# Another order of work in the first round of a mixture-of-experts stage, on four engines

## The edit

Only round 0 is touched. Each engine's list gets another order. `SPLIT` becomes (2, 6, 11, 12, 14), so GpSimd sums five units instead of four. ScalarE takes the keys and high halves ahead of reads of the queries; GpSimd takes several sums later and the normalisation's powers last; TensorE puts the transposes of the normalised rows behind unit 15; the loads of the second weights come before those of two Toeplitz matrices. VectorE still makes the low halves of units 0 and 1 and now also waits by a semaphore for the low half before; so does GpSimd's cut.

```diff
-    SPLIT = (2, 6, 9, 13)
+    SPLIT = (2, 6, 11, 12, 14)
...
         load_c(0)
+        load_dn(0, 0)
+        load_dn(0, 1)
         load_t(0, 1)
-        load_dn(0, 0)
-        load_t(0, 2)
-        load_dn(0, 1)
         load_gu(0, 0)
-        load_t(0, 3)
         load_gu(0, 1)
         load_x(1)
+        load_t(0, 2)
+        load_t(0, 3)
...
         def cut_kv(q, u):
             pool.wait_ge(kvhi_done, u + 1)
+            pool.wait_ge(kvlo_done, START + u)
...
-        pairs(0, 0)
-        first_pow(0)
-        pairs(0, 1)
         nc.gpsimd.memset(w[:], 0.0).then_inc(pool_step, 1)
...
+        pairs(0, 0)
+        pairs(0, 1)
+        first_pow(0)
+        cut_dn(0, 0)
         pairs(0, 2)
-        first_pow(1)
         pairs(0, 3)
         cut_kv(0, 2)
+        first_pow(1)
+        pairs(0, 4)
         cut_kv(0, 3)
-        pairs(0, 4)
...
-        add_terms(0, 13)
+        add_terms(0, 12)
+        first_nat_pow(0)
+        first_nat_pow(1)
+        add_terms(0, 14)
+        cut_gu(0, 0)
+        cut_gu(0, 1)
         first_nat_pow(2)
+        first_nat_pow(3)
         pairs(1, 0)
...
         keys(0, 0)
         cut_t(0, 0)
+        setup()
+        cut_dn(0, 0)
+        cut_kv(0, 0)
+        cut_kv(0, 1)
         first_norm_x(0)
-        cut_kv(0, 0)
-        first_read_q(0)
-        cut_kv(0, 1)
-        for j in range(1, TJ):
-            first_norm_x(j)
-        setup()
-        first_read_q(1)
         cut_kv(0, 2)
         cut_t(0, 1)
+        cut_kv(0, 3)
+        keys(0, 1)
+        first_read_q(0)
+        first_norm_x(1)
+        cut_kv(0, 4)
+        first_norm_x(2)
+        first_norm_x(3)
+        cut_kv(0, 5)
+        cut_kv(0, 6)
+        first_read_q(1)
+        cut_kv(0, 7)
+        keys(0, 2)
         first_read_q(2)
-        cut_kv(0, 3)
-        first_read_q(3)
-        keys(0, 1)
...
         add_skip(0, 0)
         first_stats(0)
+        cut_t(0, 0)
         first_stats(1)
+        cut_kv(0, 0)
+        cut_kv(0, 1)
         first_shift(0)
-        cut_t(0, 0)
-        cut_kv(0, 0)
...
-        first_turn_q(0)
         unit(0, 0)
         unit(0, 1)
+        first_turn_q(0)
+        unit(0, 2)
+        unit(0, 3)
         first_turn_q(1)
-        unit(0, 2)
         first_turn_q(2)
-        unit(0, 3)
-        first_turn_q(3)
         unit(0, 4)
...
+        first_turn_x3(1)
+        unit(0, 14)
+        unit(0, 15)
+        first_turn_x3(2)
+        first_turn_xn(0)
+        first_turn_x3(3)
+        first_turn_xn(1)
-        unit(0, 14)
-        first_turn_x3(2)
-        unit(0, 15)
         first_turn_xn(2)
-        first_turn_x3(3)
         first_turn_xn(3)
         logits(0)
```

More of the change, by code:

```diff
@@ L1520, in _ @@
         cut_kv(0, 5)
-        add_terms(0, 2)
         pairs(0, 6)
@@ L1524, in _ @@
         cut_kv(0, 6)
+        add_terms(0, 2)
+        pairs(0, 8)
         cut_kv(0, 7)
-        pairs(0, 8)
-        first_nat_pow(0)
         pairs(0, 9)
         cut_kv(0, 8)
-        add_terms(0, 6)
         cut_kv(0, 9)
@@ L1534, in _ @@
         cut_kv(0, 10)
+        add_terms(0, 6)
         cut_kv(0, 11)
         pairs(0, 12)
-        add_terms(0, 9)
-        first_nat_pow(1)
         pairs(0, 13)
@@ L1543, in _ @@
         pairs(0, 15)
+        add_terms(0, 11)
         cut_kv(0, 14)
         cut_kv(0, 15)
-        add_terms(0, 13)
+        add_terms(0, 12)
[4 more added lines that the diff above has]
+        cut_gu(0, 1)
         first_nat_pow(2)
+        first_nat_pow(3)
         pairs(1, 0)
-        cut_gu(0, 0)
+        cut_dn(0, 1)
         pairs(1, 1)
[L1551 to L1554, removed]
         conv_pow(1)
@@ L1885, in _ @@
         cut_t(0, 0)
+        setup()
+        cut_dn(0, 0)
+        cut_kv(0, 0)
+        cut_kv(0, 1)
         first_norm_x(0)
-        cut_kv(0, 0)
-        first_read_q(0)
-        cut_kv(0, 1)
-        for j in range(1, TJ):
-            first_norm_x(j)
-        setup()
-        first_read_q(1)
         cut_kv(0, 2)
         cut_t(0, 1)
-        first_read_q(2)
-        cut_kv(0, 3)
-        first_read_q(3)
-        keys(0, 1)
-        for u in range(4, 7):
-            cut_kv(0, u)
+        cut_kv(0, 3)
[10 more added lines that the diff above has]
+        keys(0, 2)
+        first_read_q(2)
         cut_t(0, 2)
-        keys(0, 2)
-        cut_dn(0, 0)
-        cut_kv(0, 7)
         cut_kv(0, 8)
-        first_norm_nat(0)
         cut_kv(0, 9)
         cut_kv(0, 10)
-        first_cut_xn(0)
+        first_read_q(3)
         cut_kv(0, 11)
         keys(0, 3)
+        cut_kv(0, 12)
+        cut_kv(0, 13)
         cut_t(0, 3)
-        cut_kv(0, 12)
+        cut_kv(0, 14)
+        cut_kv(0, 15)
+        keys(1, 0)
+        first_norm_nat(0)
         first_norm_nat(1)
-        cut_kv(0, 13)
-        cut_kv(0, 14)
+        cut_gu(0, 0)
+        cut_gu(0, 1)
+        first_cut_xn(0)
         first_cut_xn(1)
[L1919 to L1922, removed]
         first_norm_nat(2)
-        cut_gu(0, 0)
         first_cut_xn(2)
-        cut_gu(0, 1)
         first_norm_nat(3)
         first_cut_xn(3)
+        cut_kv(1, 0)
+        cut_dn(0, 1)
         cut_t(1, 0)
@@ L2288, in cut_kv @@
             dve.wait_ge(kvhi_done, CHD * KT * q + u + 1)
+            if q == 0:
+                dve.wait_ge(kvlo_done, START + u)
             nc.vector.tensor_tensor(pair_slot(q, u // KT, u % KT, True), kv_raw[:, u % 2], f32(pair_slot(q, u // KT, u % KT, False)),
@@ L2446, in _ @@
         first_stats(0)
+        cut_t(0, 0)
         first_stats(1)
+        cut_kv(0, 0)
+        cut_kv(0, 1)
         first_shift(0)
-        cut_t(0, 0)
-        cut_kv(0, 0)
+        add_skip(0, 1)
         first_stats(2)
         first_stats(3)
[L2453 to L2456, removed]
         cut_t(0, 1)
         setup()
+        first_shift(1)
+        multiply(0, 0)
         add_terms(0, 0)
         multiply(0, 1)
+        add_terms(0, 1)
         multiply(0, 2)
-        add_terms(0, 1)
-        add_skip(0, 2)
         multiply(0, 3)
@@ L2466, in _ @@
         multiply(0, 4)
+        add_skip(0, 2)
         add_terms(0, 4)
-        cut_t(0, 2)
-        first_add_x3(0)
-        first_nat_stats(0)
         multiply(0, 5)
@@ L2473, in _ @@
         add_terms(0, 5)
-        first_nat_shift(0)
+        cut_t(0, 2)
         multiply(0, 7)
         add_terms(0, 7)
+        multiply(0, 8)
+        add_terms(0, 8)
+        multiply(0, 9)
+        add_terms(0, 9)
         add_skip(0, 3)
-        multiply(0, 8)
-        first_cut_xn(0)
-        add_terms(0, 8)
+        multiply(0, 10)
         cut_t(0, 3)
[L2482 to L2485, removed]
+        multiply(0, 11)
         add_terms(0, 10)
-        first_nat_shift(1)
-        multiply(0, 11)
-        add_terms(0, 11)
+        first_add_x3(0)
+        first_nat_stats(0)
         multiply(0, 12)
         multiply(0, 13)
-        first_cut_xn(1)
[L2493 to L2502, removed]
+        first_add_x3(1)
+        add_terms(0, 13)
+        first_nat_stats(1)
+        multiply(0, 14)
+        first_nat_shift(0)
+        first_nat_shift(1)
+        multiply(0, 15)
+        first_add_x3(2)
+        add_terms(0, 15)
+        first_cut_xn(0)
+        first_nat_stats(2)
+        first_add_x3(3)
+        first_nat_shift(2)
+        first_cut_xn(1)
         first_nat_stats(3)
@@ L2505, in _ @@
         norm_stats(1)
+        first_cut_xn(2)
         first_cut_xn(3)
@@ L3012, in _ @@
         unit(0, 7)
+        first_turn_q(3)
         unit(0, 8)
-        first_turn_xn(0)
         unit(0, 9)
         unit(0, 10)
-        first_turn_x3(1)
         unit(0, 11)
```

## The computation

```python
kv = jnp.einsum('bhil,bhjl->bijhl', k_, v_)          # keys = values = the context
y = jnp.fft.irfft(jnp.fft.rfft(kv, n=2*L) * kernel_f, n=2*L)[..., :L]
out = y + kv * D[None, None, None, :, None]
out = jnp.einsum('bijhl,bhil->bjhl', out, q_)        # q_ = layernorm(x)
x = x + jnp.tanh(g_xattn[1]) * out
x = x + jnp.tanh(g_ffn[1]) * moe(layernorm(x))       # 6 routed experts and a shared one
```

## Baseline

| what | value |
|---|---|
| median of three runs | 2023.9 us |
| profiled execution, its time | 2022.18 us |
| profiled execution, its span | 2020.3 us |
| mean granted TensorE clock | 0.972 |
| TensorE (PE) busy | 1908.6 us, 94% |
| VectorE (DVE) busy | 1487.2 us, 74% |
| GpSimd (POOL) busy | 1021.3 us, 51% |
| ScalarE (ACT) busy | 994.1 us, 49% |

### Its profile

The page is one execution under the profiler, slowest core; times in us unless marked ns, Lnnn a source line. Parts: engine busy times, 40 slices in busy tenths (PEclk is TensorE's granted clock), DMA queues, the critical chain, the costliest instruction groups (busy, mean ns, idle before and its releaser), DMA issues.

```text
span 2020.3 us, 27306 instructions
## 1 busy us (share of the span) xinstructions
PE 1908.6 (94%) x9892; PEld 1553.9 (77%) x9922; DVE 1487.2 (74%) x2247; ACT 994.1 (49%) x1426; POOL 1021.3 (51%) x791
## 2 busy tenths in 40 slices
PE   6999769999997559999999999999999999999999
PEld 5888756666653558888888888888888888888887
DVE  5777569888885586976886886886886787688323
ACT  4447557776764225336336336435533533633532
POOL 1110144444431475665756666566565666675564
PEclk9999889999999669999999999999999999999999
DMA  5866415566646113324233243341432413421432
GB/s 203 314 240 230 177 48 136 148 162 172 150 110 135 57 36 116 95 90 150 73 108 129 84 130 97 98 136 58 152 110 69 157 63 120 146 76 59 142 100 68
DMA packets 170637, 249.72 MB, mean 124 GB/s; under 512 B 91880, under 2 KB 93288, under 8 KB 164232
## 3 DMA queue, kind: packets, MB, share of 16 engines
q1 hardware_dynamic: 170216, 247.88, 39.7%
q10 hardware_dynamic: 288, 0.10, 0.0%
HBM read 193.15 MB, written 33.69 MB: 112 GB/s over the span
## 4 chain that ended last, share of the span: by engine, by line
PE 63%; POOL 2%; issue 1%; DVE 1%; ACT 0%; DVEq 0%; POOLq 0%; ACTq 0%
PE e_ps_out L54 6%; PE e_ps_out L56 6%; PE e_ps_out L55 6%; PE e_ps_u L54 6%; PE e_ps_u L55 6%; PE e_ps_u L56 6%; PE e_ps_g L55 4%; PE e_ps_g L56 4%; PE e_ps_g L54 4%; PE e_ps_m L54 4%; PE e_ps_m L56 4%; PE e_ps_m L55 4%; PE e_ps_m L2898 1%; PE e_ps_m L2970 1%; PE e_ps_m L2959 1%
## 5 line engine op out<-in xcount | busy, mean ns | idle before, releaser
L1437 POOL TENSOR_TENSOR e_gu_lo<-e_gu_raw,e_gu_hi 128x1024 fp32r<-128x1024 f32 (+1 forms) x128 | 278.3, 2177 | 182.9 <-ACT e_gu_hi L1756 182.4
L2326 DVE TENSOR_REDUCE e_x3T<-e_zp 128x128 f32<-128x1024 f32 x124 | 257.0, 2073 | 1.2
L1442 POOL TENSOR_TENSOR e_dn_lo<-e_dn_raw,e_dn_hi 128x512 fp32r<-128x512 f32 x128 | 179.5, 1403 | 96.8 <-ACT e_dn_hi L1762 95.9
L1449 POOL TENSOR_TENSOR gate_held<-e_sg,e_wb 128x512 f32<-128x512 f32 x96 | 137.3, 1430 | 129.3 <-ACT e_sg L1770 88.8
L54 PE MATMUL e_ps_u<-e_xn_hi,e_gu_hi 128*128 128x512 f32 x512 | 201.8, 394 | 0.0
L54 PE MATMUL e_ps_out<-e_dn_hi,e_hd_hi 128*128 128x512 f32 x512 | 201.7, 394 | 0.0
L55 PE MATMUL e_ps_u<-e_xn_lo,e_gu_hi 128*128 128x512 f32 x512 | 199.8, 390 | 0.0
L56 PE MATMUL e_ps_u<-e_xn_hi,e_gu_lo 128*128 128x512 f32 x512 | 199.7, 390 | 0.0
L55 PE MATMUL e_ps_out<-e_dn_lo,e_hd_hi 128*128 128x512 f32 x512 | 199.5, 390 | 0.0
L56 PE MATMUL e_ps_out<-e_dn_hi,e_hd_lo 128*128 128x512 f32 x512 | 199.5, 390 | 0.0
L2242 DVE TENSOR_TENSOR e_hd_lo<-gate_held,e_hd_hi 128x512 fp32r<-128x512 f32 x128 | 148.5, 1161 | 67.2 <-ACT e_hd_hi L1786 66.9
(11 more groups left out here) (338 smaller groups left out, 5007.2 us busy)
## 6 DMA issues: line engine op xcount, KB each, us to landing
e_gu_raw<-in_mgu SPq DMA_DIRECT2D x96, 512.0 KB, 3.8
e_dn_raw<-in_md SPq DMA_DIRECT2D x128, 256.0 KB, 2.9
e_wb<-wts SPq DMA_DIRECT2D x8, 1536.0 KB, 7.7
c<-in_ctxT SPq DMA_DIRECT2D x8, 1024.0 KB, 7.2
raw_w<-in_w1T SPq DMA_DIRECT2D x8, 1024.0 KB, 4.8
x_held<-in_w2T SPq DMA_DIRECT2D x8, 1024.0 KB, 7.4
gates<-gate_held SPq DMA_DIRECT2D x8, 1024.0 KB, 5.5
vals<-o SPq DMA_DIRECT2D x8, 1024.0 KB, 5.1
```

The lines of the kernel that those rows point to most:

```text
L1437: nc.gpsimd.tensor_tensor(gu_lo[:, s % 2, a], gu_raw[:, s % 2, a], f32(gu_hi[:, s % 2, a]), ALU.subtract).then_inc(gulo_done, 1)
L1442: nc.gpsimd.tensor_tensor(dn_lo[:, s % 2], dn_raw[:, s % 2], f32(dn_hi[:, s % 2]), ALU.subtract).then_inc(dnlo_done, 1)
L1449: nc.gpsimd.tensor_tensor(sgw[:], sg[:], wb[:, (s - SHARED) // 2], ALU.mult).then_inc(sgw_done, 1)
L2326: nc.vector.tensor_reduce(x3T[:, lb, hh * P:(hh + 1) * P].rearrange("p (b n) -> p b n", b=B), zv(5, (1, 8), (21, 8)), AX.X, ALU.add).then_ ...
```

## A guess before measuring

The order in which engines hand units to each other bounds the stretch, dearest on GpSimd's path. -14.5 - 1 + 3 + 1 = -11.5, with 3 to 5 us more from the clock: 2023.9 - 15.9 = 2008 us, range 1992 to 2025.

## On the chip

Faster: a run takes 1.1% less time than it did.

The changed kernel took 1999.97 us (median of 4 runs, 1999.36 to 2001.31) against 2022.41 us for the kernel before beside it: ratio 0.9893, 95% interval 0.9873 to 0.9912. That is 22.4 us less, where 15.9 had been forecast. One of the four runs of the kernel before took 7173 us and is left out of the ratio; the other three took 2020.8 to 2023.9 us, and fourteen later ones have a median of 2022.45. The interval allows a gain of 18 to 26 us.

What follows compares the result with a forecast made beforehand.

Steps and rivals of the forecast that it cites:

- The place: Stretch between 650 and 760 us: no engine's work bounds it, hand-over order does; what it gains should reach the end undiminished.
- The two waits: GpSimd stands 7.2 us before a low half and 7.3 us before products, both for ScalarE; 14.5 us come off.
- 1 us for units 0 and 1: Start of the stretch: units 0 and 1 start perhaps 1 us earlier.
- The middle: GpSimd's sums: a fifth costs 3.65 us, takes 1.97 from VectorE; most sums move behind products they delayed; called even.
- The fifth sum on GpSimd: Costs GpSimd 3.65 us and takes 1.97 us from VectorE; called even together with the moved sums.
- The tail: Behind unit 15, 12 us before: transposes of normalised rows, their cuts and both weight cuts come there; grows by perhaps 3 us.
- The clock: TensorE in the stretch, mean granted clock 0.67: denser work may be granted a better clock, 3 to 5 us more gain.
- The +1 for waits that come up again between VectorE and TensorE: Some of the removed waits show up again between these two engines, costing about 1 us.

## Afterwards

### Why the prediction was right, and where its terms were not

**The main cause.** The change gained 22.4 us (2022.4 to 2000.0) by taking waits out of GpSimd's list, which with VectorE's sets the pace of the 16 units that run alone ahead of the experts; the work stayed the same. From the first key product to unit 4's low half the round takes 15.0 us instead of 34.4. With the old start put back into the changed kernel it took 2021.2 us instead of 2000.0, so the new start carries nearly all of the net gain; what the later part gains, the longer tail takes back.

**The place, right.** The prediction said that no engine was full, that the order of hand-overs bound the stretch, and that a gain there would reach the end because TensorE is saturated right behind it. The profile agrees: VectorE's 75 us of work stayed, the round shrank from 106 to 80 us, and 22.5 of the 25.9 us gained at the logits remain at the end of the span. So the gain did reach the end, but not undiminished.

**The two waits, right in kind, mis-sized both ways.** The prediction took 14.5 us off for two stalls of GpSimd, 7.2 us for a high half and 7.3 us for the next keys, both behind reads of the queries in ScalarE's list. With the high half and the keys moved ahead of the reads alone, the old kernel took 2013.4 us, 9.1 less: a wait of 4.9 us for the next high half came up behind them, since the reads were still in front of it. But the new lists also spread those reads, move units 0 and 1 ahead of TensorE's transposes and VectorE's low halves ahead of its shift; together the start gained 19.3 us. The part of it forecast apart, 1 us for units 0 and 1, came: TensorE's first matmul starts 4.1 us behind the round's start instead of 5.1. What each of the other moves brings was not run. A removed wait is worth what the next one leaves of it, and only the whole reordered start took the next ones too.

**The middle, the step that failed.** The prediction called the moved sums and powers even. They gained 9.9 us from unit 4's to unit 15's low half. In the old trace GpSimd stood 3.6 us at a power of one column and 6.0 us at a sum of products that VectorE had not made yet, both in front of low halves that were ready to be made. That was to be read in the waits, and the forecast priced only the instructions' own durations. With that power and its statistics alone put back in their old place, the changed kernel took 2008.5 us, 8.5 more; GpSimd stood 7.7 us for it. The moved sum, in front of which it had stood 6.0 us, was not put back alone. The fifth sum on GpSimd, called even too, brings the logits 1.9 us sooner: with it back on VectorE the kernel took 2002.1 us, of which the end of the span shows 0.4 to 2.2 us.

**The tail, right up to the logits, and missed behind them.** Forecast were 3 us on top of 12; from unit 15's low half to the logits it was 3.3 more, on top of 20.2. The 12 stands in no row: from unit 15's last matmul to the logits the traces have 14.5 us before and 16.3 after. Another 3.4 us were lost behind the logits, which no term had. About 1.5 of them are seven matmuls at the lower clock in the profiled execution; the other 2 came in five further runs with the same code there as well. One cause was a power for the next round that stood behind a low half which waited 6.4 us for ScalarE. With the power moved ahead of it the kernel took 1998.0 us, 2.0 less, and past the logits 1.3 us came back besides the clock's 1.5. VectorE's statistics of the next round, moved behind the third tile's cut, brought 1.7 us more by the medians and 2.4 in the profile: 1996.3 us, 26 us faster than the old kernel.

**The clock, not found.** Forecast were 3 to 5 us from a better granted clock. It did rise, from 0.67 to 0.81 over the round, where TensorE is busy for 62% of the time instead of 55%. But where idle transposes held it at 1.00 (2.4 GHz) for 20 us, where it otherwise was 0.83, the kernel took 2001.7 us and the logits came no sooner; with idle transposes ahead of unit 0, which raised it from 0.66 to 0.83 for 10 us, it took 2001.1 us. In both stretches GpSimd and VectorE feed the units, and TensorE has time to wait at either level. Neither run raised the clock over the whole round, so what the step from 0.67 to 0.81 was worth isn't measured; these two stretches give no sign of 3 to 5 us. The Trainium skill, "TensorE: Matmul & The Clock Gate", Part 1, says that the default state is throttled and that activity releases the throttle; the idle transposes agree with it, from 0.83 to 1.00. That the release was worth nothing in these two stretches, where TensorE isn't the one waited for, is this case's own result.

**The loads, not foreseen.** The order of loads looked neutral. It was not: with the old one alone put back the kernel took 2003.6 us, since ScalarE then waits 3.7 us for the down weights that its new list cuts ahead of unit 0. It is a condition of the new order, not a gain of its own.

So -14.5 - 1 became -19.3, the middle's 0 became -9.9, and the tail's +3 became +3.3. The +1 for waits that come up again between VectorE and TensorE has no part of its own in this count; the +3.4 behind the logits had no term. The clock's -4.4, the part of its 3 to 5 us that the forecast of 15.9 took in, isn't visible. That is -22.5 us for -15.9. The start and the middle gained 13.7 us more than forecast; the clock that gave nothing and the loss behind the logits took 7.8 of that back. That the total came within 7 us is partly luck.

### What to carry to other kernels

Where engines work their lists in order and hand small pieces round, price an instruction by what waits behind it and not by its duration: a power of 0.56 us held its engine for 7.7. Ask of each item in a list that feeds others whether its input is ready when its turn comes, put what others wait for ahead, and follow the removed wait to the next one in the same list. When an item moves ahead, its load has to move with it.

### What the runs showed of the hardware

The same VectorE subtraction of 128x512 took 0.68 us in one place and 1.54 us in another, in the new kernel. Here each stands with the GpSimd product that ran when it began, and the one behind that:

```profile
651.68 1.04 POOL L1458 TENSOR_TENSOR e_kv_raw<-e_ke 128x512 f32<-128x512 f32 x1 [0.34 <-ACT e_ke L1830]
652.59 0.68 DVE L2289 TENSOR_TENSOR e_t_lo<-gate_held,e_t_hi 128x512 fp32r<-128x512 f32 x1
652.68 0.77 POOL L1461 TENSOR_TENSOR e_kv_raw<-e_ke 128x64 f32<-128x64 f32 x1
...
699.88 1.03 POOL L1458 TENSOR_TENSOR e_kv_raw<-e_ke 128x512 f32<-128x512 f32 x1
699.92 1.54 DVE L2289 TENSOR_TENSOR e_hd_lo<-gate_held,e_hd_hi 128x512 fp32r<-128x512 f32 x1
700.88 0.76 POOL L1461 TENSOR_TENSOR e_kv_raw<-e_ke 128x64 f32<-128x64 f32 x1
```

Both have GpSimd beside them all the time, so that alone doesn't tell them apart. What does is how much of GpSimd's instruction was left when the subtraction began: 0.13 us of it cost nothing, 0.99 us cost 0.86. The other such subtractions in the round fall on the same line in both traces: each is longer than 0.68 us by what was left less 0.13, to 0.01 us, and none is shorter.

| trace, start of the subtraction | GpSimd's instruction had left | it took |
|---|---|---|
| new, 652.59 | 0.13 us | 0.68 us |
| new, 685.34 | 0.51 | 1.06 |
| new, 660.75 | 0.63 | 1.18 |
| new, 699.92 | 0.99 | 1.54 |
| before, 654.76 | 0.07 | 0.68 |
| before, 717.23 | 0.28 | 0.83 |
| before, 667.05 | 0.92 | 1.47 |
| before, 695.43 | 1.36 | 1.92 |

And GpSimd's next product of 128x64, which begins while the subtraction runs, takes 0.76 or 0.77 us instead of 0.32. So the rows look as if the two engines take turns here: the one that begins second stands until the other is nearly done. The Trainium skill, "GPSIMD Engine Reference", section 8, says that GpSimd shares its SBUF interfaces with VectorE and that they contend where VectorE reads two inputs from SBUF; this subtraction reads two. The rows fit that, but no run here isolated it. It may bear on how far such a round can be packed: at 93% and 87% the two engines now meet more often.
